# Feed-forward layers of a two-layer macaron network: outer groups of hidden chunks by token block, six gate/up buffers, one down buffer

## Chip, cores and metric

One Trainium2 chip, eight cores. Each core takes one of the eight sequences of the batch (2048 tokens of 1024 values), runs the same program on it with the same weights, and exchanges nothing with the others. The time is device microseconds of the slowest core.

## The reference

With x of shape (8, 2048, 1024), float32, and `ln` a layer norm without gain or bias:

```
def ffn(x, wg, wu, wd):            # int32 weights, scaled by 1/127
    h = silu(x @ wg.T) * (x @ wu.T)   # 1024 -> 3072
    return h @ wd.T                   # 3072 -> 1024

x = x + 0.5 * ffn(ln(x))           # FFN 0, weights of layer 0
x = x + linear_attention(ln(x))    # L0: 16 heads, softplus features, causal, output projection
x = x + 0.5 * ffn(ln(x))           # FFN 1, weights of layer 0 again
x = x + 0.5 * ffn(ln(x))           # FFN 2, weights of layer 1
x = x + softmax_attention(ln(x))   # L1: one head of width 1024, full 2048 x 2048 scores
x = x + 0.5 * ffn(ln(x))           # FFN 3, weights of layer 1 again
```

## The kernel before

The residual `R` (16 tiles of 128 tokens, float32) and the normed, transposed input `XT` (bf16) stay on the core through all six stages. All else shares one region `U`: the weights, the hidden values and the attention's work space lie at column offsets (`GU`, `HB`, `WD`, `WQ`, ...) that are reused from stage to stage. Every engine has its own program in a fixed order written out by hand; semaphores join them.

A feed-forward stage (`pe_ffn`, `act_ffn`, `dve_ffn`, with f = 0 to 3) takes the 24 hidden chunks of 128 in four groups of six. In a group, for each chunk h, for each token block b of 512 tokens, a **unit**: eight matmuls of the gate (line 184) and eight of up (line 189) into one of three PSUM pairs. ScalarE takes silu of the gate half (line 531), VectorE multiplies by the up half into the hidden buffer (line 678). After the 24 units come 16 **down tiles** (line 216): 12 matmuls each for 128 tokens, which VectorE adds to `R` (line 686). A pair is free for the third use after its own when VectorE has read it (`ffn_freed`).

The weights come by DMAs of GpSimd's queue that cast int32 to bf16: a ring of four gate/up buffers, each refilled when the four units of its chunk are done, and two down buffers (`pool_ffn`); attention weights by `pool_weight`. The queue is in order: a wait in it holds all that follows.

The norm for the next stage is made tile by tile: `dve_stats` (line 645, 651) on VectorE, `act_rs` (Ln and Exp) on ScalarE, `dve_apply` (line 658), `pe_turn` (line 150: eight transposes of 128x128), `act_xev` (line 510: copy into `XT`). In the last group of a stage, VectorE does the residual, the statistics and the apply of the tile before, for each down tile. TensorE turns tile i-3 behind down tile i; the last three tiles are turned among the next stage's first units (`LATE`). FFN 0 makes its own norms from x at the start: four tiles ahead of each of the first four units. Ahead of FFN 3 eight tiles of `80 + t` are turned, between the last scores and the last product with V (line 441), and the other eight among the first units.

At the start of FFN 1 the first down load waits for L0's last output projection (`p_wo`, line 905), at the start of FFN 3 for L1's last product and the turning of its tile 95 (`p_pv`, `p_xt`, lines 907 and 908); the gate/up chunks 1 to 3 stand behind it in the queue.

Of the kernel before, what the change touches and what calls it, by code (L numbers as in the profile page):

```python
# [27 lines left out]
UW = 54784  # L28
GU, HB, WD = 0, 24576, 36864

WQ, WK, WV, WO = 0, 8192, 16384, 24576
QT, KT, V65, KTK, AM, OTK, OT, SBD = 32768, 36864, 40960, 45120, 46144, 46912, 47936, 49984

MQ, WV1, QP, WKT, VT, WQT, BV, PTB, PP = 0, 8192, 8192, 16384, 24576, 40960, 49152, 49152, 51200

XNK, TMP = 51200, 53248


C_EPS, C_EPSA, C_BN, C_MV, C_LNV, C_RS = 0, 1, 4, 28, 36, 40
C_DEN, C_RDEN = 48, 60  # L40
C_MX, C_MM, C_MT, C_BI, C_SU, C_L, C_RL = 72, 80, 82, 84, 88, 96, 98
C_WUC, C_RT, C_BQK = 104, 128, 144
# [3 lines left out]
SEMS = ("d_c", "d_bv", "gu0", "gu1", "gu2", "gu3", "wd0", "wd1", "w_q", "w_k", "w_v", "w_o",  # L46
# [14 lines left out]
def build():  # L61
# [24 lines left out]
    SM = sb("SM", [128, 160], F32)  # L86
# [28 lines left out]
    def xn_tile(n):  # L115

        p, i = n // 16, n % 16
        if p < 5:
            return u(XNK + (n % 2) * 1024, 1024)
        return u(WKT + i * 1024, 1024) if i < 8 else u(WQT + (i - 8) * 1024, 1024)  # L120
# [5 lines left out]
    def ffn_freed(e, f, use):  # L126

        s = use - 3
        if s < 0:
            if f == 2:  # L130
                e.wait_ge(S["v_res"], 128 + s + 1)
            return
        g, r = s // 40, s % 40
        if r < 24:
            e.wait_ge(S["v_h"], 96 * f + 24 * g + r + 1)
        else:
            e.wait_ge(S["v_res"], 64 * f + 16 * g + r - 24 + 1)


    LATE = ({0: (4, 5, 6, 7), 1: (8, 9, 10, 11), 2: (12, 13, 14, 15)},  # L140
            {0: (14,), 1: (15,)}, {0: (13,), 1: (14, 15)},
            {0: (8, 9, 10), 1: (11, 12, 13), 2: (14, 15)})
# [11 lines left out]
    def late_bank(f, i):  # L154
        return 7 if f == 1 else 6 + i % 2

    def pe_ffn(e, f, last):
        p = FLN[f]
        use = 0
# [9 lines left out]
        if f == 3:  # L169
            e.wait_ge(S["x_ev"], 88)  # L170
        for g in range(4):
            for h in range(6):
                k = 24 * f + 6 * g + h
                e.wait_ge(S[f"gu{k % 4}"], 16 * (k // 4 + 1))
                for b in range(4):
                    pr = PAIR[(FSTART[f] + use) % 3]
                    w = GU + (k % 4) * 2048
                    ffn_freed(e, f, use)
                    if f == 3 and use == 2:
                        e.wait_ge(S["v_r1"], 16)  # L180
                    if g == 0 and h == 0:
                        e.wait_ge(S["x_ev"], 16 * p + 4 * b + 4)
                    for dc in range(8):
                        m = e.matmul(pr[:, 0:512], u(w + dc * 128, 128),  # L184
                                     XT[:, dc * T + b * 512:dc * T + b * 512 + 512],
                                     start=dc == 0, stop=dc == 7)
                    m.then_inc(S["p_gate"], 1)
                    for dc in range(8):
                        m = e.matmul(pr[:, 512:1024], u(w + 1024 + dc * 128, 128),  # L189
                                     XT[:, dc * T + b * 512:dc * T + b * 512 + 512],  # L190
                                     start=dc == 0, stop=dc == 7)
                    m.then_inc(S["p_u"], 1)
                    if use < 4:
                        for i in LATE[f].get(use, ()):
                            n = 16 * p + i
# [170 lines left out]
    def pe_l1(e):  # L366
# [114 lines left out]
        for t in range(8):  # L481
            if t >= 4:
                e.wait_ge(S["x_ev"], 80 + t - 3)
# [408 lines left out]
    def pool_ffn(e, f, l):  # L892
        if f == 1:
            e.wait_ge(S["p_q"], 56)
# [116 lines left out]
```

## Time and profile before

| | us |
|---|---|
| three timings | 3019.72, 3105.57, 3450.72 (median 3105.57) |
| profiled execution | 3020.54, its slowest core's span 3019.0 |
| spans of the eight cores | 3006.9 to 3019.0 |
| TensorE matmul busy | 2782.5 |
| VectorE, ScalarE busy | 1109.2, 595.0 |

The profile is of one execution, on its slowest core (core 4). Times within it are microseconds from the start of the span. "x8" is a count of instructions; a row that joins several gives the time from the first's start to the last's end. What stands in brackets behind a row is the idle time of the engine just before it and what ended it. Matmuls overlap, so their single durations are longer than the distance from one to the next.

### The profile page before, as it was taken

How to read it: one execution, taken by the hardware profiler on the slowest of the kernel's cores; microseconds unless marked ns; L12 is line 12 of the kernel's file. 1: busy time of each engine (PE TensorE's matmuls, PEld its weight loads, DVE VectorE, ACT ScalarE, POOL GpSimd, SP SyncE). 2: the span in 40 equal slices, each digit the busy share in tenths (PEclk: the TensorE clock that was granted, in tenths of full speed). 3: DMA queues.
4: the chain of work that ended last, by engine and by line, in shares of the span. 5: the costliest groups of instructions: out<-in, count | busy, mean ns of one | idle time of the engine just before them, and what ended most of it. 6: DMA issues, size and time to landing. Idle time of an engine off the chain costs nothing.

```text
span 3019.0 us, 37249 instructions; the slowest of 8 cores (3006.9 to 3019.0 us)
## 1 busy us (share of the span) xinstructions
PE 2782.5 (92%) x14216; PEld 1304.5 (43%) x14216; DVE 1109.2 (37%) x1703; ACT 595.0 (20%) x1070; POOL 71.6 (2%) x125
## 2 busy tenths in 40 slices
PE   4899999878678699999989999999989997999999
PEld 2444444444334344444444444444444443444444
DVE  3232332744544513223272332337244441323223
ACT  3201101344334210110131101012122232010110
POOL 0000000000000000000000000000000000000000
PEclk7899999988788799999999999999999998999999
DMA  6313124200000141321303022131000004230302
GB/s 162 49 21 57 18 46 70 41 16 1 1 1 8 18 81 18 53 43 20 56 18 60 15 49 49 22 63 29 1 1 1 1 8 66 39 56 15 56 15 112
DMA packets 35420, 110.01 MB, mean 36 GB/s; under 512 B 2736, under 2 KB 2864, under 8 KB 35248
## 3 DMA queue, kind: packets, MB, share of 16 engines
q0 software_dynamic: 30064, 90.19, 18.3%
q1 hardware_dynamic: 5184, 17.44, 1.6%
q8 instruction: 119, 1.95, 0.3%
q14 instruction: 53, 0.43, 0.0%
HBM read 189.41 MB, written 8.39 MB: 66 GB/s over the span
## 4 chain that ended last, share of the span: by engine, by line
PE 85%; DVE 8%; issue 4%; DMA 2%; ACT 1%; DVEq 0%; SPq 0%; POOL 0%; ACTq 0%; POOLq 0%
PE P L184 22%; PE P L189 22%; PE P L216 18%; PE P L453 4%; PE P L441 4%; PE P L298 4%; DVE SM L645 3%; PE P L234 3%; PE P L417 2%; DVE R L686 2%; PE P L306 2%; PE P L377 2%; DMA U<-gu_h 1%; PE P L395 1%; PE P L150 1%
## 5 line engine op out<-in xcount | busy, mean ns | idle before, releaser
L184 PE MATMUL P<-XT,U 128*128 128x512 bf16 x3072 | 737.0, 383 | 23.6 <-DMA U<-gu_h 16.7
L189 PE MATMUL P<-XT,U 128*128 128x512 bf16 x3072 | 730.8, 381 | 0.0
L216 PE MATMUL P<-U 128*128 128x512 bf16 x3072 | 671.5, 379 | 0.0
L678 DVE TENSOR_TENSOR U<-U,P 128x512 bf16<-128x512 bf16 x384 | 264.1, 688 | 1104.2 <-PE P L189 1099.4
L531 ACT ACTIVATE U<-P 128x512 bf16<-128x512 f32 x384 | 229.3, 597 | 1581.2 <-PE P L184 1581.1
L184 PEld LDWEIGHTS P<-XT,U 128*128 128x128 bf16 x3072 | 302.1, 99 | 391.9 <-issue 37.8
L189 PEld LDWEIGHTS P<-XT,U 128*128 128x128 bf16 x3072 | 302.2, 98 | 368.1 <-issue 9.9
L216 PEld LDWEIGHTS P<-U 128*128 128x128 bf16 x3072 | 299.1, 98 | 354.0
L686 DVE SCALAR_TENSOR_TENSOR R<-P,R 128x1024 f32<-128x1024 f32 x256 | 313.2, 1223 | 295.5 <-PE P L216 295.5
L150 PE MATMUL P<-IDN,U 128*128 128x128 bf16 x768 | 65.4, 237 | 83.7 <-DVE U L658 51.7
L645 DVE BATCH_NORM_STATS2 SM<-R 128x6 f32<-128x512 f32 x192 | 123.2, 684 | 20.8 <-DMA R<-x 15.0
L298 PE MATMUL P<-XT,U 128*128 128x512 bf16 x512 | 118.5, 390 | 0.0
L453 PE MATMUL P<-XT,U 128*128 128x512 bf16 x512 | 113.1, 379 | 3.5 <-DVE U L815 3.5
L441 PE MATMUL P<-U 128*128 128x512 bf16 x512 | 113.2, 379 | 0.0
L510 ACT ACTIVATE XT<-P 128x1024 bf16<-128x1024 bf16 x96 | 96.1, 1020 | 77.9 <-PE P L150 77.7
L901 POOL DMA_DIRECT2D U<-gu_h x96 | 51.7, 540 | 2436.9 <-PE P L189 1707.3
L150 PEld LDWEIGHTS P<-IDN,U 128*128 128x128 bf16 x768 | 51.8, 106 | 112.0 <-issue 106.6
L234 PE MATMUL P<-U 128*128 128x512 bf16 x256 | 82.6, 481 | 3.6 <-DVE R L716 1.4
L502 ACT ACTIVATE SM<-SM 128x1 f32<-128x1 f32 x96 | 28.2, 294 | 284.0 <-DVE SM L651 283.9
L658 DVE TENSOR_SCALAR U<-R,SM 128x1024 bf16<-128x1024 f32 x96 | 77.9, 811 | 9.0 <-ACT SM L505 8.3
L723 DVE TENSOR_TENSOR U<-P,MSK 128x768 bf16<-128x768 f32 (+1 forms) x48 | 41.6, 866 | 101.5 <-PE P L245 101.5
L453 PEld LDWEIGHTS P<-XT,U 128*128 128x128 bf16 x512 | 49.7, 98 | 63.7 <-issue 4.9
(84 smaller groups left out, 1284.4 us busy)
## 6 DMA issues: line engine op xcount, KB each, us to landing
U<-gu_h POOLq DMA_DIRECT2D x96, 512.0 KB, 5.3
U<-dn_h POOLq DMA_DIRECT2D x16, 1536.0 KB, 15.3
R<-x SPq DMA_DIRECT2D x16, 512.0 KB, 29.6
y<-R SPq DMA_DIRECT2D x16, 512.0 KB, 2.7
U<-wv_h POOLq DMA_DIRECT2D x2, 2048.0 KB, 25.9
U<-wk_h POOLq DMA_DIRECT2D x1, 2048.0 KB, 21.3
U<-wq_h POOLq DMA_DIRECT2D x1, 2048.0 KB, 17.6
U<-wo_h POOLq DMA_DIRECT2D x1, 2048.0 KB, 17.3
```

The source lines that it names most:

```text
L150: m = e.transpose(bank16(b)[:, c * 128:c * 128 + 128], src[:, c * 128:c * 128 + 128], IDN[:])
L184: m = e.matmul(pr[:, 0:512], u(w + dc * 128, 128), XT[:, dc * T + b * 512:dc * T + b * 512 + 512], start=dc == 0, stop=dc == 7)
L189: m = e.matmul(pr[:, 512:1024], u(w + 1024 + dc * 128, 128), XT[:, dc * T + b * 512:dc * T + b * 512 + 512], start=dc == 0, stop=dc == 7)
L216: m = e.matmul(pr[:, half * 512:half * 512 + 512], u(HB + h * 2048 + i * 128, 128), u(w, 512), start=h == 0, stop=h == 5)
L234: m = e.matmul(bank(6), u(OT + (t % 2) * 1024 + ec * 128, 128), u(WO + ec * 1024 + half * 512, 512), start=ec == 0, stop=ec == 7)
L298: m = e.matmul(bank(b), u(w + dc * 1024, 128), XT[:, dc * T + j * 512:dc * T + j * 512 + 512], start=dc == 0, stop=dc == 7)
L441: m = e.matmul(P2[:, half * 512:half * 512 + 512], u(PTB + sc * 128, 128), u(VT + sc * 1024 + half * 512, 512), start=sc == 0, stop=sc == 15)
L453: m = e.matmul(bank(b), u(QP + (j % 2) * 4096 + ec * 512 + c * 128, 128), XT[:, ec * T + b * 512:ec * T + b * 512 + 512], start=ec == 0, s ...
L531: e.activation(u(TMP + (un % 3) * 512, 512), pr[:, 0:512], AF.Silu, scale=INV127).then_inc(S["a_silu"], 1)
L645: m = e.bn_stats(sm(b + 6 * h, 6), R[:, i * D + h * 512:i * D + h * 512 + 512])
L678: e.tensor_tensor(u(HB + h * 2048 + b * 512, 512), u(TMP + (un % 3) * 512, 512), pr[:, 512:1024], op=ALU.mult).then_inc(S["v_h"], 1)
L686: e.scalar_tensor_tensor(rt, pr[:, 0:1024], S_DOWN, rt, op0=ALU.mult, op1=ALU.add).then_inc(S["v_res"], 1)
```

## The change

The work of a feed-forward stage becomes an explicit list, `ORDER`, of units (g, h, b) and down tiles (g, i), which all three engines walk.

- Group 0 runs block by block: six units (all six chunks) of token block 0, then of block 1, and so on. Groups 1 and 2 stay chunk by chunk. Group 3 runs block by block too, with the down tiles of a block behind the first unit of the next block: tiles 0 to 3, 4 to 7 and 8, 9; tiles 10 to 15 end the stage.
- Six gate/up buffers in place of four, one down buffer in place of two (`pool_group`). A chunk is refilled when the last unit that reads it in `ORDER` is done, the down buffer when all down tiles of the group before are done. The offsets of the regions differ by stage.
- The attention weights are loaded between the groups of the stage before. Ahead of FFN 1 and FFN 3 the gate/up chunks of the first group are loaded as their regions come free (chunks 0 to 3, then 4 and 5), before the down load.
- Norms: `dve_stats` follows each down tile as before. `act_rs` comes in batches behind the second unit of a block, one `dve_apply` behind each of the following units, and `pe_turn` with `act_xev` (`turned_after`) one unit later. In group 3, tiles 0 to 9 are normed and turned that way; 10 to 15 are applied and turned in the first units or matmul groups of the stage after. Eight sets of norm scalars in place of four.
- FFN 0: tiles 0 to 3 ahead of the first unit, then four tiles in each of the first three blocks of group 0. FFN 3: tiles 80 to 83 turned ahead of the last product with V, 84 to 95 in the first three blocks of group 0.

Cut to its core, the new lines and a few old ones (the old functions stand above):

```diff
-UW = 54784
-GU, HB, WD = 0, 24576, 36864
...
+UW = 54848
+GU = (0, 24576, 24576, 0)
+WD = (12288, 36864, 36864, 12288)
+HB = (18432, 0, 0, 24576)
...
+    def ffn_order():
+        for b in range(4):
+            for h in range(6):
+                yield 0, h, b
+        for i in range(NTL):
+            yield 0, i
+        for g in (1, 2):
+            for h in range(6):
+                for b in range(4):
+                    yield g, h, b
+            for i in range(NTL):
+                yield g, i
+        for b in range(4):
+            for h in range(6):
+                yield 3, h, b
+                if h == 0 and b:
+                    for i in range(4 * b - 4, 4 * b if b < 3 else 10):
+                        yield 3, i
+        for i in range(10, NTL):
+            yield 3, i
+    ORDER = tuple(ffn_order())
+    UNITS = [w for w in ORDER if len(w) == 3]
+    NUNIT = {w: i + 1 for i, w in enumerate(UNITS)}
+    LAST = [max(NUNIT[(k // 6, k % 6, b)] for b in range(4)) for k in range(24)]
...
+    def hid(f, g, h, b):
+        return HB[f] + (h * 2048 + b * 512 if g < 3 else (b % 2) * 3072 + h * 512)
+    def turned_after(f, g, h, b):
+        if g == 0 and f in (0, 3) and b < 3 and h >= 2:
+            return 16 * FLN[f] + 4 * b + 2 + h
+        if g == 3 and f < 3 and b and 2 <= h < (6 if b < 3 else 4):
+            return 16 * (FLN[f] + 1) + 4 * b - 6 + h
+        if f == 1 and g == 0 and b == 0 and h < 2:
+            return 16 * 2 + 14 + h
+        if f == 2 and g == 0 and 1 <= 6 * b + h <= 6:
+            return 16 * 3 + 9 + 6 * b + h
+        return None
...
+        for use, w in enumerate(ORDER):
+            pr = PAIR[(FSTART[f] + use) % 3]
+            g = w[0]
+            ffn_freed(e, f, use)
+            if len(w) == 3:
+                h, b = w[1], w[2]
                 k = 24 * f + 6 * g + h
...
+                c = GU[f] + (k % 6) * 2048
+                e.wait_ge(S[f"gu{k % 6}"], 16 * (k // 6 + 1))
+                if f == 3 and use == 2:
+                    e.wait_ge(S["v_r1"], 16)
+                if g == 0 and h == 0:
+                    e.wait_ge(S["x_ev"], 16 * p + 4 * b + 4)
...
+                m.then_inc(S["p_gate"], 1)
...
+                m.then_inc(S["p_u"], 1)
+                n = turned_after(f, g, h, b)
+                if n == 46:
+                    e.wait_ge(S["a_ot"], 16)
+                elif n is not None:
+                    e.wait_ge(S["x_ev"], n if n == 47 else n - 1)
+                if n is not None:
+                    pe_turn(e, n, late_bank(f, n))
+            else:
+                i, b = w[1], w[1] // 4
+                e.wait_ge(S["wd"], 16 * (4 * f + g + 1))
+                e.wait_ge(S["v_h"], 96 * f + NUNIT[(g, 5, b)])
...
                 m.then_inc(S["p_dn"], 1)
...
-                    n = 16 + 12 + g
+                if j == 0 and 1 <= g <= 6:
+                    n = 16 + 9 + g
                     e.wait_ge(S["x_ev"], n - 1)
-                    pe_turn(e, n, 6 + (12 + g) % 2)
+                    pe_turn(e, n, 6 + n % 2)
...
-            for t in {0: (13,), 1: (14, 15)}.get(i, ()):
-                e.wait_ge(S["x_ev"], 64 + t - 1)
-                pe_turn(e, 64 + t, 6 + t % 2)
+            if 1 <= i <= 6:
+                n = 64 + 9 + i
+                e.wait_ge(S["x_ev"], n - 1)
+                pe_turn(e, n, 6 + n % 2)
...
-        for t in range(8):
-            if t >= 4:
-                e.wait_ge(S["x_ev"], 80 + t - 3)
-            pe_turn(e, 80 + t, t % 4)
+        for t in range(4):
+            pe_turn(e, 80 + t, t)
...
+            e.activation(u(TMP + (un % 3) * 512, 512), pr[:, 0:512], AF.Silu,
+                         scale=INV127).then_inc(S["a_silu"], 1)
+            if f == 0 and g == 0 and h == 1 and b < 3:
+                for i in range(4 * b + 4, 4 * b + 8):
+                    act_rs(e, i)
+            if not last and g == 3 and h == 1 and b:
+                for i in range(4 * b - 4, 4 * b if b < 3 else 10):
                     act_rs(e, 16 * (p + 1) + i)
...
+            if f == 3 and g == 0 and b == 0 and h == 1:
+                act_rs(e, 95)
+            n = turned_after(f, g, h, b)
+            if n is not None:
+                act_xev(e, n, late_bank(f, n))
+        if not last:
+            for i in range(10, NTL):
+                act_rs(e, 16 * (p + 1) + i)
...
+        if f == 0:
+            for i in range(4):
+                e.wait_ge(SX[i], 16)
+                dve_stats(e, i)
+                if i:
+                    dve_apply(e, i - 1)
+            dve_apply(e, 3)
+        for use, w in enumerate(ORDER):
+            pr = PAIR[(FSTART[f] + use) % 3]
+            if len(w) == 2:
+                g, i = w
                 d = 64 * f + 16 * g + i
...
                 rt = R[:, i * D:i * D + D]
                 e.wait_ge(S["p_dn"], d + 1)
                 e.scalar_tensor_tensor(rt, pr[:, 0:1024], S_DOWN, rt, op0=ALU.mult,
...
                 if g == 3 and not last:
                     e.wait_ge(S["v_res"], d + 1)
                     dve_stats(e, 16 * (p + 1) + i)
...
+                continue
+            g, h, b = w
+            un = 96 * f + NUNIT[w]
+            if f == 0 and g == 0 and h == 0 and b < 3:
+                for i in range(4 * b + 4, 4 * b + 8):
+                    e.wait_ge(SX[i], 16)
+                    dve_stats(e, i)
+            e.wait_ge(S["p_u"], un)
+            e.wait_ge(S["a_silu"], un)
+            e.tensor_tensor(u(hid(f, g, h, b), 512), u(TMP + (un % 3) * 512, 512),
+                            pr[:, 512:1024], op=ALU.mult).then_inc(S["v_h"], 1)
+            if f == 0 and g == 0 and 1 <= h <= 4 and b < 3:
+                dve_apply(e, 4 * b + 3 + h)
+            if not last and g == 3 and b and 1 <= h <= (4 if b < 3 else 2):
+                dve_apply(e, 16 * (p + 1) + 4 * b - 5 + h)
+            if f == 2 and g == 0 and 1 <= 6 * b + h <= 4:
+                dve_apply(e, 16 * 3 + 11 + h)
+            if f == 3 and g == 0 and b == 0 and h == 2:
+                dve_apply(e, 95)
+        if not last:
+            dve_apply(e, 16 * (p + 1) + 10)
+            dve_apply(e, 16 * (p + 1) + 11)
...
+    def pool_group(e, f, g):
+        l = f // 2
+        for h in range(6):
+            k = 24 * f + 6 * g + h
+            if g:
+                e.wait_ge(S["p_u"], 96 * f + LAST[6 * g - 6 + h])
+            elif f == 1:
+                e.wait_ge(S["p_q"], 56 if h < 4 else 64)
+            elif f == 2:
+                e.wait_ge(S["p_u"], 96 + LAST[18 + h])
+            elif f == 3 and h < 4:
+                e.wait_ge(S["p_q1"], 32)
+            elif f == 3:
+                e.wait_ge(S["p_s"], 64)
+            e.dma_start(out=u(GU[f] + h * 2048, 2048), in_=gu_h[l][6 * g + h, :, :],
...
+        if g or f == 2:
+            e.wait_ge(S["p_dn"], 64 * f + 16 * g)
+        elif f == 1:
+            e.wait_ge(S["p_v"], 32)
+        elif f == 3:
+            e.wait_ge(S["p_xt"], 82)
+        e.dma_start(out=ap3(U, UW, WD[f], [[1024, 6], [1, 1024]]),
...
     def gpsimd_prog(e):
         e.memset(u(SBD, 1040), 0.0).then_inc(S["o_const"], 1)
...
+        pool_group(e, 0, 0)
+        pool_group(e, 0, 1)
         pool_weight(e, WK, "wk", "w_k")
+        pool_group(e, 0, 2)
         pool_weight(e, WV, "wv", "w_v")
+        pool_group(e, 0, 3)
+        pool_weight(e, WQ, "wq", "w_q")
         e.wait_ge(S["p_u"], 96)
...
+        pool_weight(e, WO, "wo", "w_o")
         e.wait_ge(S["p_dn"], 64)
         e.wait_ge(S["o_const"], 1)
         e.memset(ap3(U, UW, V65 + 64, [[65, 64], [1, 1]]), 1.0).then_inc(S["o_ones"], 1)
...
+        for g in range(4):
+            pool_group(e, 1, g)
+        pool_group(e, 2, 0)
+        pool_group(e, 2, 1)
+        pool_weight(e, WKT, "wkt", "w_kt")
+        pool_group(e, 2, 2)
         pool_weight(e, WV1, "wv1", "w_v1")
...
+        pool_group(e, 2, 3)
         pool_weight(e, WQT, "wqt", "w_qt")
...
+        for g in range(4):
+            pool_group(e, 3, g)
```

## Rows read from the trace of the kernel before

**Rows 1.** The page, parts 1 and 4: busy times, shares of the ending chain
```profile
PE 2782.5 (92%) x14216; PEld 1304.5 (43%) x14216; DVE 1109.2 (37%) x1703; ACT 595.0 (20%) x1070; POOL 71.6 (2%) x125
...
PE 85%; DVE 8%; issue 4%; DMA 2%; ACT 1%; DVEq 0%; SPq 0%; POOL 0%; ACTq 0%; POOLq 0%
```

**Rows 2.** Window of core 0: length; PE PEld DVE ACT POOL; PEclk; DMA; GB/s
```profile
98.00:538.00 440.00, 437.84 (x2000) 199.40 (x2039) 122.01 (x140) 54.33 (x91) 14.80 (x25) 1.00 0.28 44
```

**Rows 3.** The chain that ended last, FFN 0 group 0: start, duration, work
```profile
96.34 1.73 PE P L184 x8
...
165.40 41.44 PE P L216 x192
```

**Rows 4.** Timeline at the start: start, duration, instruction, [idle before it]
```profile
28.71 3.57 PE L184 MATMUL P<-XT,U 128*128 128x512 bf16 x8 [1.29 <-ACT XT L510]
```

**Rows 5.** DMA of x's tile 7, issued at 7.0: time to landing
```profile
DMA to landing us min/median/max: 31.7/31.7/31.7
```

**Rows 6.** First gate/up chunks 2 and 3, issued at 4.0 and 4.5: to landing
```profile
DMA to landing us min/median/max: 35.2/37.6/40.0
```

**Rows 7.** The page, part 6: DMA issues, KB each, median us to landing
```profile
U<-gu_h POOLq DMA_DIRECT2D x96, 512.0 KB, 5.3
...
U<-wk_h POOLq DMA_DIRECT2D x1, 2048.0 KB, 21.3
...
U<-wo_h POOLq DMA_DIRECT2D x1, 2048.0 KB, 17.3
```

**Rows 8.** All sixteen down loads: time to landing
```profile
DMA to landing us min/median/max: 13.6/15.3/27.0
```

**Rows 9.** The chain, end of FFN 0 into L0
```profile
538.36 2.60 PE P L216 x12
541.06 1.24 DVE R L686
...
544.04 1.21 DVE R L686
...
626.62 13.83 PE P L306 x64
```

**Rows 10.** Groups by line and form: count, busy, mean ns
```profile
L510 ACT ACTIVATE XT<-P 128x1024 bf16<-128x1024 bf16 x96 | 96.1, 1020 | 77.9 <-PE P L150 77.7 <-issue 0.2
L658 DVE TENSOR_SCALAR U<-R,SM 128x1024 bf16<-128x1024 f32 x96 | 77.9, 811 | 9.0 <-ACT SM L505 8.3
...
L502 ACT ACT_TABLE_LOAD x7 | 9.0, 1283 | 44.3 <-DVE SM L651 44.3
```

**Rows 11.** Timeline, first units of FFN 1
```profile
1062.95 3.57 PE L184 MATMUL P<-XT,U 128*128 128x512 bf16 x8 [3.81 <-DMA U<-gu_h]
```

**Rows 12.** The chain, from FFN 1 to FFN 2 and to L1
```profile
1066.52 2.71 PE P L189 x8
...
1507.80 2.60 PE P L216 x12
...
1650.60 41.44 PE P L216 x192
...
2023.56 2.60 PE P L216 x12
...
2088.14 48.35 PE P L377 x224
```

**Rows 13.** Timeline, end of L1 into FFN 3
```profile
2481.19 3.76 PE L150 MATMUL P<-IDN,U 128*128 128x128 bf16 x32 [3.76 <-ACT XT L510]
...
2498.88 1.01 PE L150 MATMUL P<-IDN,U 128*128 128x128 bf16 x8 [2.64 <-ACT XT L510]
...
2499.69 3.02 PE L184 MATMUL P<-XT,U 128*128 128x512 bf16 x8
```

**Rows 14.** The chain, FFN 3 group 0
```profile
2504.43 0.46 PE P L150 x8
...
2600.28 41.44 PE P L216 x192
```

More of the change, by code:

```diff
@@ L168, in pe_ffn @@
             e.wait_ge(S["v_sadd"], 48)
[L169 to L172, printed above, removed]
-                k = 24 * f + 6 * g + h
[L174 to L195, printed above, removed]
-                            if f == 1 and i == 14:
-                                e.wait_ge(S["a_ot"], 16)
-                            elif f == 3 and i < 10:
-                                e.wait_ge(S["a_pt"], 16)
-                                e.wait_ge(S["v_pt"], 16)
-                            elif f == 1:
-                                e.wait_ge(S["x_ev"], n)
-                            else:
-                                e.wait_ge(S["x_ev"], n - 1)
-                            pe_turn(e, n, late_bank(f, i))
-                    use += 1
-            gg = 4 * f + g
-            e.wait_ge(S[f"wd{gg % 2}"], 16 * (gg // 2 + 1))
-            for i in range(NTL):
-                pr = PAIR[(FSTART[f] + use) % 3]
-                ffn_freed(e, f, use)
-                e.wait_ge(S["v_h"], 96 * f + 24 * g + 20 + i // 4 + 1)
@@ L219, in pe_ffn @@
                 m.then_inc(S["p_dn"], 1)
-                use += 1
-                if g == 3 and not last and i >= 3:
-                    n = 16 * (p + 1) + i - 3
-                    e.wait_ge(S["x_ev"], n - 1)
-                    pe_turn(e, n, 6 + (i - 3) % 2)
     ROT6 = (2, 3, 4, 5, 0, 1)
@@ L562, in act_l0 @@
                 ln(j, g)
-                if j == 0 and g in (1, 2, 3):
-                    act_xev(e, 28 + g, 6 + g % 2)
+                if j == 0 and 1 <= g <= 6:
+                    act_xev(e, 25 + g, 6 + (25 + g) % 2)
                 if j and g == 2:
@@ L600, in act_l1 @@
     def act_l1(e):
-        act_xev(e, 64 + 13, 7)
-        act_xev(e, 64 + 14, 6)
-        act_xev(e, 64 + 15, 7)
+        for n in range(64 + 10, 64 + 16):
+            act_xev(e, n, 6 + n % 2)
         for q in range(16):
@@ L625, in act_l1 @@
             e.activation(u(PTB, 1024), bank16(6), AF.Copy).then_inc(S["a_pt"], 1)
-        for t in range(8):
-            act_xev(e, 80 + t, t % 4)
-        act_rs(e, 80 + 15)
+        for t in range(4):
+            act_xev(e, 80 + t, t)
     def scalar_prog(e):
@@ L690, in dve_ffn @@
                     dve_stats(e, 16 * (p + 1) + i)
-                    if i:
-                        dve_apply(e, 16 * (p + 1) + i - 1)
-            if g == 3 and not last:
-                dve_apply(e, 16 * (p + 1) + 15)
+                continue
+            g, h, b = w
+            un = 96 * f + NUNIT[w]
+            if f == 0 and g == 0 and h == 0 and b < 3:
[17 more added lines that the diff above has]
+            dve_apply(e, 16 * (p + 1) + 11)
     def dve_l0(e):
@@ L764, in dve_l0 @@
                 fin(j, g)
+                if j == 0 and 1 <= g <= 4:
+                    dve_apply(e, 16 + 11 + g)
                 if g == 0 and j:
```

180 lines of the change are left out of this document (64 added, 116 removed).

## The prediction

> **What bounds the kernel now.** I read first the page's shares: TensorE is busy for 2782.5 of 3019.0 us and carries 85% of the ending chain; VectorE is busy for 37%, yet carries 8% of it [rows 1]. So TensorE bounds the kernel, and there must be a few stretches in which VectorE does. The windows say where TensorE loses nothing: from 98 to 538, nearly all of FFN 0, it is never idle at a granted clock of 1.00, the full 2.4 GHz; that held on all eight cores, of which core 0 stands here [rows 2]. A time gain can therefore only come from the stage borders. The chain in order of time then gives the unit of account: 20 units run from 96.34 to 165.40 without a gap, so a **unit** costs 3.453 us, and 16 down tiles cost 41.44, 2.59 each [rows 3]; the turning of a tile costs 0.46 [rows 14]. With these I compare, border by border, what TensorE took with what its work needs. All is on core 4, the slowest.
>
> The losses: at the start, norms come four tiles at a time ahead of each of the first four units, so only from 96.34 on is TensorE fed. At the end of FFN 0, 1 and 2, VectorE takes longer per tile (residual, statistics, apply) than TensorE's 2.59 + 0.46. At the start of FFN 1 and 3, chunk 1 stands behind a down load that is issued late.
>
> **Start of FFN 0.** The first unit starts at 28.71 as now [rows 4]; what precedes it (four tiles) is unchanged. Now the down tiles of group 0 start at 165.40 [rows 3]. In the new order the six units of block 0 need only these four tiles. The first unit runs at the half clock, 3.57 + 2.71 = 6.3 us, as the unit after the wait at FFN 1 did [rows 11, 12]; TensorE is busy from then on, so the rest is taken at the full clock: 23 x 3.453 = 79.4. Twelve turnings add 5.5. The last of a block's four tiles is turned straight before the next block needs it: 1.29 us of idling, as seen behind such a copy at 28.71 [rows 4], three times, 3.9. Sum 95.1.
>
> Is the cover there? VectorE does the statistics of tiles 4 to 7 ahead of its first multiply. Tile 7 landed at 7.0 + 31.7 = 38.7 [rows 5]; its statistics and the multiply end about 41, and TensorE needs that PSUM pair at its fourth unit, 28.7 + 6.3 + 6.9 = 41.9; I add 0.5 for the tile turned then. Chunks 4 and 5 now stand ahead of the first down load in the queue. Four chunks and the down load, worth seven chunks, landed by 4.5 + 40.0 = 44.5, and the sixth equivalent by 4.0 + 35.2 = 39.2 [rows 6]; so chunk 5 lands near 39 to 40 and is wanted at 28.7 + 6.3 + 4 x 3.9 = 51. The down load, wanted at 124, has ample time. Group 0's down tiles start at 28.7 + 95.1 + 0.5 = 124.3: **gain 41.1**.
>
> **FFN 0 into L0.** From 538.36 to 626.62 + 13.83 = 640.45 it takes 102.1 us [rows 9]. The work is 41.44 of down tiles, 24 projections of 1.727 (half a unit each) and 16 turnings: 90.2. In the new last group only tiles 10 to 15 stand bare behind TensorE. VectorE's cycle without the apply is 544.04 - 541.06 = 2.98 [rows 9] against 2.59: it starts on tile 10 when that is over, 12.8 us before TensorE ends the last, and needs 6 x 2.98 = 17.9, so it is done 5.1 us after; with 0.81 for the apply [rows 10] tile 10 can be turned 6.1 after, while TensorE comes to it 3.5 after (two projections). That leaves a wait of 2.6, no more, since tiles 11 to 15 follow at one projection and one turning each. A wait of 2.64 was followed by a turning of 1.01 in place of 0.46 and a half-unit of 2.81 in place of 1.73 (3.02 against 1.89 as the timeline counts it) [rows 13], so 1.6 more at the half clock. Gain 102.1 - 90.2 - 4.2 = **7.7**; bounds 6.5 (a full clock loss of 2.8 [rows 11, 12]) and 11.9 (no wait).
>
> **FFN 1 into FFN 2.** 1507.80 to 1650.60 is 142.8 [rows 12]; the work is 41.44 + 24 x 3.453 + 16 x 0.46 = 131.6. Tile 10 is turned behind the second unit, 6.9 us after the last down tile, later than VectorE's 6.1: no wait. **Gain 11.2**. **FFN 2 into L1**: 2023.56 to 2088.14 + 48.35 = 2136.49 is 112.9 [rows 12]; the work is 41.44 + 16 x 3.453 + 7.4 = 104.1; the turning of tile 10 stands after two V tiles, again 6.9 us. **Gain 8.8**.
>
> **Start of FFN 1.** Six chunks and the down load now come during L0's last block, on projections that end long before. What goes is the wait of 3.81 for chunk 1 and the half clock after it, 3.57 + 2.71 - 3.45 = 2.8 [rows 11, 12]. **Gain 6.6**; what is late next is nothing, since tiles 46 and 47 are turned where they were.
>
> **L1 into FFN 3.** TensorE has turned four tiles at 2477.4 and then waits 3.76 for ScalarE to copy the first two of them [rows 13]. In the new order the product with V (32 matmuls, 6.9) comes there. It waits only for ScalarE's copy of the probabilities, which is in front of the two copies, at 2481.19 - 0.25 - 1.02 = 2479.9 [rows 10, 13]; so it starts at 2480.1, with 1.6 for the clock as above, and ends at 2488.6. Chunks 0 to 5 are there: 4 and 5 are freed by the last scores at 2468, and a chunk lands in 5.3 [rows 7]. Then 82.9 for 24 units, 5.5 for 12 turnings, 3.9 for three block changes: down tiles at 2580.9 in place of 2600.28 [rows 14]. **Gain 19.4**; it contains the whole wait for chunk 1 that now stands at 2512.
>
> **What is added and costs nothing.** *ScalarE* changes tables between silu and the norm's functions some 20 times more, at 1.28 us [rows 10]; a batch of four tiles with both loads takes about 5 us, and the three PSUM pairs give a unit's readers two further units, 6.9 us. Without that cover it would be 5 us for each of 13 batches. *VectorE* in a block of group 3: four cycles of 2.98 beside 10.4 us of down tiles leave it 4 us behind, and it gets that back in the five units after (3.45 each, for 0.7 and 0.81 of work). *One down buffer*: its load is issued at the end of the group before. In groups 1 and 2 it is wanted 83 us later. In group 3 it is wanted after seven units, 24.2 us. The sixteen loads took 13.6 to 27.0, median 15.3 [rows 8]; the 27.0 is the first one, amid x. In FFN 0 and 2 a 2 MB weight is issued right behind it; the load of `wk`, with another behind it, took 21.3 against 17.3 for `wo` alone [rows 7], so I take 4 more: 20 with the issue. Cover 4 us; at 27.0 it would cost 3 us twice. *Chunks of the next group*: the last is freed with the last unit (in a stage's last group, 15.5 us before its end), and wanted five units later.
>
> **Sum.** 41.1 + 7.7 + 11.2 + 8.8 + 6.6 + 19.4 = 94.8. The profiled execution took 3020.54 (span 3019.0 and 1.5 around it): 3020.5 - 94.8 = **2926 us**. This is 3.1% under that execution and 5.8% under the median of the three timings, 3105.57; the lowest of them, 3019.72, is the one that the execution stands for. About 2% is what a measurement here tells from no change.
>
> **Rivals.** *A: the first block is held by DMA* (with its clock). The engines' share of DMA is full until about 52 us, and two more chunks come in that time. For it: x's tile 7 has 1 us to spare, and a late one delays VectorE, then ScalarE's batch, then the turnings. Against: the queue's order as shown by the landings [rows 5, 6]. A delay of 5 to 9 us in each of two blocks, with 2.8 for the clock each time: about +18, 2944.
> *B: the norms stay on the path* in the three last groups: the waits at borders become waits inside the blocks (ScalarE's batch, then the multiply, then the pair). For it: VectorE's 2.98 is over 2.59, and the batches are new. Against: TensorE has three pairs of slack. If all of the 27.7 us of these three borders stays lost: 2954. This is also the case that the change does not do what it says.
> *C: slower, by the clock.* The dense work of eight cores now runs through with fewer pauses; suppose the chip then grants less clock, for the whole of it. The timings of 3105.57 and 3450.72 show that this very program can take 86 and 431 us more than in the profiled execution, which no row here explains. With the 431 on top the time is 3357; the change is nil where 94.8 of them come, some fifth. Against: stretches of 440 us without a pause on all eight cores are at 1.00 now [rows 2], and the change puts nothing denser in their place.
> The Trainium skill, "TensorE: Matmul & The Clock Gate", section "Seeing it yourself", states that a whole die goes to 13/16 of the clock (1.95 GHz) once a third core of it runs dense matmuls. By an estimate from that page some 2600 us of dense work would take 600 more, and the kernel before would already bear it. Rows 2 show 1.00 and not 0.81 in such a stretch, and the sum goes by them.
>
> **Chances and range.** The sum as it stands 0.77, A 0.09, B 0.08, C 0.04, leaving 0.02 for others. The terms' bounds move the sum by -4 (no wait and no clock loss into L0) to +12 (down load late twice, clock losses full, small waits at the block changes), so its own range is 2914 to 2938. Unpriced small gaps inside the new order can only add. Range: 2908 to 2957, which takes in A and B and leaves out C and an edge. Faster by over 2% (under 2960) has 0.90, within 2% 0.05, slower 0.05.
>
> **What the profile after would show.** Group 0's down tiles of FFN 0 start near 124; no gap at TensorE between 35 and L0 longer than 1.5 us; L0's first V projections end about 592; FFN 1's second chunk starts without a wait; the last product with V stands behind four turnings and FFN 3 straight behind it; TensorE's busy time per unit is unchanged. I am wrong if the first block has waits for chunks or x, if down tiles in group 3 wait for their weights, or if the clock in units is below 1.00.

## The result and the profile after

The change makes the kernel faster: the ratio of after to before is 0.9698, 95% interval 0.9684 to 0.9713. The profiled execution took 2928.84 us against 3020.54 (2926 forecast), its spans are 2924.9 to 2927.2. In many executions here the cores of one die run at a lower granted clock, so the spans compared below are those of cores without that ("undisturbed": a mean of 0.968 or more, where nothing else is said; the profile before, with more waits and half clock of its own, has 0.957 to 0.959).

The gain is not the same on every core. Before, the spans of cores 0, 5 and 6 were 3006.9 to 3011.0 and those of the other five 3017.7 to 3019.0. The chunk that stood behind a down load came sooner on those three: TensorE waited 1.8 to 2.2 for it in FFN 1 and 9.1 to 9.8 in FFN 3, against 2.7 to 4.1 and 11.9 to 13.1 on the others. That is 5 to 6 of the 8 to 12 us between them and core 4; where the rest lies is open. With those waits gone, all eight cores lie within 2.3. So the change is worth 81 to 84 us on three cores and 92 to 93 on five, and the time, which is the slowest core's, shows the larger figure.

The page of after, its slowest core (core 0), parts 1 and 4:

```profile
PE 2733.6 (93%) x13950; PEld 1297.5 (44%) x14216; DVE 1105.9 (38%) x1703; ACT 623.2 (21%) x1090; POOL 71.3 (2%) x125
...
PE 90%; DVE 4%; issue 3%; DMA 1%; ACT 1%; SPq 0%; DVEq 0%; ACTq 0%
```

VectorE's 8% of the ending chain are 4% now, with the same 1106 us of work (1109 in [rows 1]): what it does is the same, but beside TensorE.

For the terms I read core 4 on both sides, as the rows before are of core 4. From its timeline, its chain (start, duration, work) and the line of L0's output projections, core 4 of after: first unit; down tiles of FFN 0's group 0; V projections of L0's first block; L0's last output projections; down tiles of group 0 in FFN 1 and FFN 2; V of L1; down tiles of group 0 in FFN 3.

```profile
32.34 3.57 PE L230 MATMUL P<-XT,U 128*128 128x512 bf16 x8 [1.28 <-ACT XT L541]
...
128.56 41.44 PE P L252 x192
...
584.22 13.83 PE P L338 x64
...
L266 PE MATMUL P<-U x16: 582/631/634, 990.6 to 998.1; 128*128 128x512 bf16 x16
...
1082.56 41.44 PE P L252 x192
...
1586.99 41.44 PE P L252 x192
...
2032.71 31.08 PE P L409 x144
...
2508.50 41.44 PE P L252 x192
```

For one of these events neither the rows nor the prediction have the time before. It is here, core 4 of before, with the row of FFN 1's down tiles:

```profile
L234 PE MATMUL P<-U x64: 376/598/634, 987.8 to 1043.6; 128*128 128x512 bf16 x64
```

```profile
1134.84 41.44 PE P L216 x192
```

The start of a chain row is the event to compare, for V its end; for the output projections it is the last start in the line's row. Against these and [rows 3, 9, 12, 14] the lead of after grows like this:

| up to | before | after | lead | this term | forecast |
|---|---|---|---|---|---|
| FFN 0, group 0 down tiles | 165.4 | 128.6 | 36.8 | 36.8 | 41.1 |
| L0, first V projections done | 640.4 | 598.0 | 42.4 | 5.6 | 7.7 |
| L0, last output projection | 1043.6 | 998.1 | 45.5 | 3.1 | 0 |
| FFN 1, group 0 down tiles | 1134.8 | 1082.6 | 52.3 | 6.8 | 6.6 |
| FFN 2, group 0 down tiles | 1650.6 | 1587.0 | 63.6 | 11.3 | 11.2 |
| L1, V done | 2136.5 | 2063.8 | 72.7 | 9.1 | 8.8 |
| FFN 3, group 0 down tiles | 2600.3 | 2508.5 | 91.8 | 19.1 | 19.4 |
| end of the span | 3019.0 | 2927.2 | 91.8 | 0.0 | 0 |

Four terms are within 0.3 us. Two are smaller than forecast, and one that was not forecast makes up for half of that: by luck, as nothing in the prediction stands for it.

**The start.** VectorE on core 4 of before, the statistics of x's tile 3:

```profile
23.00 1.29 DVE L645 BATCH_NORM_STATS2 SM<-R 128x6 f32<-128x512 f32 x2 [1.42 <-DMA R<-x]
```

and on core 4 of after, tiles 3 and 7, then the second of the three changes of block (the others are at 59.82 and 107.68, with the same 1.26):

```profile
26.63 1.29 DVE L680 BATCH_NORM_STATS2 SM<-R 128x6 f32<-128x512 f32 x2 [2.49 <-DMA R<-x]
...
42.10 1.29 DVE L680 BATCH_NORM_STATS2 SM<-R 128x6 f32<-128x512 f32 x2 [1.79 <-DMA R<-x]
...
83.75 1.89 PE L230 MATMUL P<-XT,U 128*128 128x512 bf16 x8 [1.26 <-ACT XT L541]
```

Tile 3 is there 3.6 us later than before, so is the first unit (32.34 against 28.71 in [rows 4]), and tile 7 at 42.1 in place of 38.7 [rows 5]. From the first unit on, group 0 took 96.2 us, where the sum had 95.6; the three waits of 1.26 at the changes of block are as forecast.

**FFN 0 into L0.** TensorE on core 4 of after, turnings among the first projections:

```profile
553.70 0.61 PE L198 MATMUL P<-IDN,U 128*128 128x128 bf16 x8 [2.82 <-DVE U L693]
...
562.81 0.61 PE L198 MATMUL P<-IDN,U 128*128 128x128 bf16 x8 [0.68 <-DVE U L693]
...
568.07 0.61 PE L198 MATMUL P<-IDN,U 128*128 128x128 bf16 x8 [0.68 <-DVE U L693]
```

The first wait is 2.82 (2.6 forecast), but two more of 0.68 follow for VectorE's applies, which I had ruled out. The half clock stands behind the first wait, here in the half-unit at 554.15, which takes 1.89 at the full clock:

```profile
554.15 2.77 PE L330 MATMUL P<-XT,U 128*128 128x512 bf16 x8
```

All eight cores have these waits, 4.2 us together, but only cores 0, 4, 5 and 6 run at the half clock behind the first. From FFN 0's group 0 down tiles to the end of L0's first V projections the other four take 467.7 to 467.8, these 469.3 to 469.5, where the kernel before took 475.0 to 475.1 on every core. So this term is 5.6 on core 4 and 7.2 on half of the cores.

### The profile page after: what moved, and what is told of

It reads as the page before. It is cut to its first block, busy times and chain, and to the rows that moved or that the text cites. A ratio compares the mean times of both kernels' runs of the same rounds, so it can differ in the third digit from the quotient of the medians.

```text
span 2927.2 us, 37525 instructions; the slowest of 8 cores (2924.9 to 2927.2 us)
## 1 busy us (share of the span) xinstructions
PE 2733.6 (93%) x13950; PEld 1297.5 (44%) x14216; DVE 1105.9 (38%) x1703; ACT 623.2 (21%) x1090; POOL 71.3 (2%) x125
## 3 DMA queue, kind: packets, MB, share of 16 engines
q0 software_dynamic: 30064, 90.19, 19.1%
## 4 chain that ended last, share of the span: by engine, by line
PE 90%; DVE 4%; issue 3%; DMA 1%; ACT 1%; SPq 0%; DVEq 0%; ACTq 0%
PE P L235 22%; PE P L230 22%; PE P L252 22%; PE P L474 4%; PE P L486 4%; PE P L330 4%; PE P L266 3%; PE P L450 2%; PE P L338 2%; PE P L409 2%; DMA R<-x 1%; PE P L198 1%; PE P L428 1%; DVE SM L680 1%; DVE SF L798 1%
## 5 line engine op out<-in xcount | busy, mean ns | idle before, releaser
L230 PE MATMUL P<-XT,U 128*128 128x512 bf16 x3004 | 720.5, 380 | 12.4 <-ACT XT L541 8.9
L235 PE MATMUL P<-XT,U 128*128 128x512 bf16 x3009 | 720.1, 379 | 3.4
L252 PE MATMUL P<-U 128*128 128x512 bf16 x3009 | 664.3, 379 | 3.3
L235 PEld LDWEIGHTS P<-XT,U 128*128 128x128 bf16 x3072 | 300.7, 98 | 362.6 <-issue 0.4
L252 PEld LDWEIGHTS P<-U 128*128 128x128 bf16 x3072 | 300.6, 98 | 362.4
L230 PEld LDWEIGHTS P<-XT,U 128*128 128x128 bf16 x3072 | 298.1, 98 | 359.0 <-issue 12.4
L330 PE MATMUL P<-XT,U 128*128 128x512 bf16 x497 | 118.0, 392 | 1.3 <-issue 0.7
L474 PE MATMUL P<-U 128*128 128x512 bf16 x499 | 114.0, 383 | 3.7 <-ACT U L661 3.1
L486 PE MATMUL P<-XT,U 128*128 128x512 bf16 x504 | 112.4, 379 | 3.8 <-DVE U L863 3.4
L266 PE MATMUL P<-U 128*128 128x512 bf16 x243 | 75.3, 464 | 8.4 <-issue 4.0
L474 PEld LDWEIGHTS P<-U 128*128 128x128 bf16 x512 | 50.4, 99 | 64.5 <-issue 5.3
L330 PEld LDWEIGHTS P<-XT,U 128*128 128x128 bf16 x512 | 51.1, 101 | 60.7 <-issue 6.7
L486 PEld LDWEIGHTS P<-XT,U 128*128 128x128 bf16 x512 | 49.7, 98 | 63.5 <-issue 4.7
```

The lines of the kernel that those rows point to most:

```text
L230: m = e.matmul(pr[:, 0:512], u(c + dc * 128, 128), XT[:, dc * T + b * 512:dc * T + b * 512 + 512], start=dc == 0, stop=dc == 7)
L235: m = e.matmul(pr[:, 512:1024], u(c + 1024 + dc * 128, 128), XT[:, dc * T + b * 512:dc * T + b * 512 + 512], start=dc == 0, stop=dc == 7)
L252: m = e.matmul(pr[:, half * 512:half * 512 + 512], u(hid(f, g, h, b) + (i % 4) * 128, 128), u(WD[f] + h * 1024 + half * 512, 512), start=h ...
L266: m = e.matmul(bank(6), u(OT[t % 2] + ec * 128, 128), u(WO + ec * 1024 + half * 512, 512), start=ec == 0, stop=ec == 7)
L330: m = e.matmul(bank(b), u(w + dc * 1024, 128), XT[:, dc * T + j * 512:dc * T + j * 512 + 512], start=dc == 0, stop=dc == 7)
L474: m = e.matmul(P2[:, half * 512:half * 512 + 512], u(PTB + sc * 128, 128), u(VT + sc * 1024 + half * 512, 512), start=sc == 0, stop=sc == 15)
```

## Experiments

Each is an edit of the changed kernel, but for the eleventh, compared with its undisturbed spans of 2924.9 to 2927.2.

**1. Hold the chunks back until x is in.**

```diff
+            if f == 0 and g == 0 and h == 1:
+                e.wait_ge(SX[3], 16)
             e.dma_start(out=u(GU[f] + h * 2048, 2048), in_=gu_h[l][6 * g + h, :, :],
```

> The changed kernel, but GpSimd's queue issues gate/up chunks 1 to 5 and the first down load only when tile 3 of x has landed. Theory 1 (the first tiles of x came 3.6 us later than before because five gate/up chunks share the DMA engines with them): tiles 0 to 3 land by about 14 us or earlier, the first unit starts at 23 to 25 in place of 32.3, the later chunks still come in time (about 4.3 us each from 14 on, chunk 5 at about 40), and the span falls by 6 to 9 us to 2918 to 2921. Rival (the queue's order does not matter, the tiles are late for another reason such as x's own issue): first unit at 32 as now, span 2927, or longer by late chunks.

Undisturbed spans (four cores) 2916.4 to 2919.7, some 8 us less. Core 1, timeline:

```profile
17.00 3.02 POOL L956 DMA_DIRECT2D U<-gu_h  x5 [14.37 <-DMA R<-x]
...
25.01 3.57 PE L230 MATMUL P<-XT,U 128*128 128x512 bf16 x8 [1.26 <-ACT XT L541]
...
42.09 1.89 PE L230 MATMUL P<-XT,U 128*128 128x512 bf16 x8 [0.38 <-DMA U<-gu_h]
...
46.98 1.89 PE L230 MATMUL P<-XT,U 128*128 128x512 bf16 x8 [0.83 <-DMA U<-gu_h]
```

The first unit starts at 25.0 (32.2 on that core of the changed kernel), and the chunks held back cost only 0.38 and 0.83 of waiting. The tiles of x are late because of the chunks: theory 1.

**2. L0's turnings later.**

```diff
-                if j == 0 and 1 <= g <= 6:
-                    n = 16 + 9 + g
+                if j == 0 and 3 <= g <= 8:
+                    n = 16 + 7 + g
```

(and the same shift on ScalarE.)

> The changed kernel, with tiles 26 to 31 turned behind L0's projections 3 to 8 in place of 1 to 6. Theory (the border FFN 0 to L0 lost 4.2 us of waits for VectorE's apply, as the profile has it: 2.82 + 0.68 + 0.68): the waits go, span down by 3 to 5 us to 2922 to 2924, unless the half clock in L0 falls differently (another 3 us either way). Rival (softplus work on ScalarE and VectorE bounds these projections, not the turnings): the waits move to the projections, span 2926 to 2928.

2920.4 to 2923.2 on four cores, 4.3 less. The stretch from FFN 0's first down tiles to the end of the first V projections takes 464.6 or 464.7 on all four: 3.1 less on core 1 and 4.7 less on cores 0 and 6, which in the changed kernel had the half clock there. The rest of L0 is 1.9 shorter on core 1 and 1.3 longer on core 7, for no reason that the edit gives. The waits of the turnings for VectorE are gone, and 1.4 us of waits for ScalarE's copies are there in their place (core 1):

```profile
PE P L198 <- ACT XT L541: 1.4, 2, 1.1
```

**3. FFN 1's last group as before the change.** `ORDER` by stage: for f = 1 group 3 chunk by chunk, then 16 down tiles with

```diff
+                    if f in OLDEND and i:
+                        dve_apply(e, 16 * (p + 1) + i - 1)
```

and tiles 61 to 63 turned behind FFN 2's first three units.

> The changed kernel with group 3 of FFN 1 alone as before: 24 units chunk by chunk, 16 down tiles, each followed by residual, statistics and apply on VectorE, three tiles turned in FFN 2. Theory (that border's gain of 11 is all VectorE's 3.75 us per tile against TensorE's 3.05): from FFN 1's last 16 down tiles to FFN 2's group 0 down tiles again 142.8 us against 131.4, span 2938 to 2939. Rival (the gain came from group 0 of FFN 2 by block or from the earlier loads, which stay): span up by under 3.

2935.1 and 2936.5 on the two undisturbed cores, 9 to 10 more. On core 1 FFN 1's group 0 down tiles to FFN 2's take 513.4 in place of 504.4: 9.0. Core 1, waits in that border, where the changed kernel has none:

```profile
PE P L203 <- ACT XT L550: 7.0, 11, 1.5
```

ScalarE's copy of a tile stands behind the norm functions of the tile that VectorE has just done, and VectorE goes from residual to residual in 3.75 us (1499.96, 1503.71, 1507.46) with 0.24 of idling in each, against TensorE's 3.05. So its cycle sets the pace there. The order and the spreading of the norms carry this border, and the rival is out; where the other 2 of the 11 us lie is open.

**4. The old order of the queue at FFN 1 and 3.**

```diff
+            if g == 0 and h == 0 and f == 1:
+                e.wait_ge(S["p_wo"], 32)
+                down(e, f, g)
+            if g == 0 and h == 0 and f == 3:
+                e.wait_ge(S["p_pv"], 16)
+                down(e, f, g)
```

> The changed kernel with the down load of FFN 1 and of FFN 3 ahead of gate/up chunks 1 to 5 again, waiting for L0's last output projection and for L1's last product with V. Theory (a chunk behind the down load lands 17 us after it): in block order chunk 1 is wanted after one unit, so TensorE waits about 14 us for it in each stage and some 1 us more for each chunk after, with 2.8 of half clock: plus 17 to 24 for each stage, span 2961 to 2975. Rival (DMA was hidden anyway, and the gain at these stages came from the turnings): span up by under 8.

2953.8 to 2962.2 on the cores at 0.963 and more (the half clock behind the new waits is in that mean), 29 to 37 more. Core 1, waits:

```profile
PE P L230 <- DMA U<-gu_h: 28.9, 2, 14.5
```

Two waits of 14.5, and 2.8 of half clock each, are 34.5. On core 0 FFN 1 takes 98.7 from L0's last projection to its first down tiles in place of 84.3, and FFN 3, from L1's last product with V, 107.1 in place of 92.7. Less than the 17 to 24 each that I wrote, since the later chunks came in time; but a new order by blocks with the old queue would have given away a third of the gain or more.

**5. The down load of each last group 13.8 us later.**

```diff
             e.wait_ge(S["p_dn"], 64 * f + 16 * g)
+            if g == 3:
+                e.wait_ge(S["p_u"], 96 * f + 76)
```

> The changed kernel, with the down load of each group 3 issued 13.8 us later (after four units of that group). Theory (the single down buffer's load has a cover of about 24.2 us in group 3 and needs 14 to 20 of it): it now lands at about 13.8 + 15 = 29 in FFN 1 and 3 and a little later in FFN 0 and 2, where 2 MB stand behind it, so TensorE waits 4 to 9 us at the first down tile in each of the four stages, with 2.8 of half clock each; undisturbed cores at 2925 + 27 to 47 = 2952 to 2972. Rival (the load has far more cover than that, being fast when it is alone): span up by under 4.

2934.2 to 2949.1 on cores 0 to 3 (0.966 to 0.969), 9 to 23 more; both theories missed. The waits, core 1 and core 2:

```profile
PE P L252 <- DMA U<-dn_h: 7.7, 4, 3.8
```

```profile
PE P L252 <- DMA U<-dn_h: 16.4, 4, 5.6
```

The queue issues the load 14.3 us into the group, and it is wanted at 24.2: with waits of 1.2 to 5.9 it took 11 to 16. The landing of the sixteen down loads, core 1 of the changed kernel:

```profile
DMA to landing us min/median/max: 10.8/12.4/48.0
```

12.4 is the median (12.4 to 14.9 over the eight cores), 15.3 before [rows 8]. So the cover of the one down buffer is 8 to 12 us, not the 4 of the prediction, and the 2 MB behind it cost little: on core 1 FFN 0's wait was 3.8 and FFN 2's 1.6, where FFN 1's and 3's were 1.2.

**6. The down load second at the start, as before.**

```diff
+            if g == 0 and h == 0 and f == 0:
+                down(e, f, g)
```

> The changed kernel with the first down load of FFN 0 issued second, behind chunk 0, as before the change. Theory 1 (what delays x's first tiles is the kind of load that shares the engines: gate/up chunks have rows of twice the size of the down load's and take more of each engine's turn): x's tile 3 is there at 23 again and the first unit starts at 28.7 in place of 32.3. But chunk 1 lands at 34 to 35 and the others about 5 us apart, as units want them every 3.5 to 3.9, so the last ones are 2 to 5 us late and the stage gains nothing: span within 3 of 2926. Rival (the tiles are late since more bytes are asked for in all): first unit at 32 still, span 2930 or more.

2923.2 to 2925.7 on four cores: within 3 of 2926, as written. Core 3, timeline:

```profile
22.16 1.29 DVE L680 BATCH_NORM_STATS2 SM<-R 128x6 f32<-128x512 f32 x2 [0.96 <-DMA R<-x]
...
27.88 3.57 PE L230 MATMUL P<-XT,U 128*128 128x512 bf16 x8 [1.28 <-ACT XT L541]
...
38.70 1.89 PE L230 MATMUL P<-XT,U 128*128 128x512 bf16 x8 [0.85 <-DMA U<-gu_h]
...
47.92 1.89 PE L230 MATMUL P<-XT,U 128*128 128x512 bf16 x8 [0.56 <-DMA U<-gu_h]
...
52.92 1.89 PE L230 MATMUL P<-XT,U 128*128 128x512 bf16 x8 [0.94 <-DMA U<-gu_h]
```

With the same bytes in all, in another order, tile 3 is there at 22.2, and the first unit starts 4.4 us sooner than on that core of the changed kernel (32.3). Waits for chunks, 2.4 us, take half of it back, so group 0's down tiles come 1.7 sooner (126.8 against 128.5); these go again at L0, where this core has the half clock now and had none (469.5 against 467.8). So it is which load shares the engines with x, not how many bytes.

**7. FFN 3's turnings one unit earlier.**

```diff
-        if g == 0 and f in (0, 3) and b < 3 and h >= 2:
-            return 16 * FLN[f] + 4 * b + 2 + h
+        if g == 0 and f == 0 and b < 3 and h >= 2:
+            return 4 * b + 2 + h
+        if g == 0 and f == 3 and b < 3 and 1 <= h <= 4:
+            return 16 * 5 + 4 * b + 3 + h
```

> The changed kernel with the twelve turnings of FFN 3's group 0 one unit earlier (behind units 1 to 4 of a block in place of 2 to 5). Theory (at each change of block TensorE waits 1.27 for the copy of the tile just turned, three times): these three waits go, undisturbed cores 3.8 us down, 2921 to 2923. Rival (it is the chunk or the PSUM pair that is late there): no change.

2921.0 to 2922.3 on three cores, 2925.3 on one: 4 less. From 2400 to 2515 core 0 of the changed kernel waits

```profile
PE P L230 <- ACT XT L541: 3.8, 3, 1.3
PE P L474 <- ACT U L661: 3.1, 1, 3.1
```

and core 0 here has the second alone (its line numbers are two higher):

```profile
PE P L476 <- ACT U L663: 3.1, 1, 3.1
```

**8. Experiments 1, 2 and 7 together**, with tile 2 of x as the point to wait for.

> Three edits together: GpSimd's queue holds gate/up chunks 1 to 5 until tile 2 of x has landed, L0's six turnings behind projections 3 to 8, FFN 3's turnings one unit earlier. Each takes away a wait at another place, so they should add: 8 to 9 (the first alone gave 8.4), 4.3 and 3.8, together 16 to 17: undisturbed cores at 2909 to 2911, and 3.6% under the kernel before. Rival (the half clock in L0 shifts and takes some back): 2911 to 2914.

2906.7 to 2910.5 on six cores, on average 17 below the changed kernel where 8, 4 and 4 make 16: they add.

**9. Each tile's norm functions on ScalarE by themselves.**

```diff
-            if f == 0 and g == 0 and h == 1 and b < 3:
-                for i in range(4 * b + 4, 4 * b + 8):
-                    act_rs(e, i)
+            if f == 0 and g == 0 and 1 <= h <= 4 and b < 3:
+                act_rs(e, 4 * b + 3 + h)
```

(likewise in the last groups.)

> The changed kernel with ScalarE's norm functions one tile behind each of the units 1 to 4 of a block in place of four tiles behind unit 1. It has 24 more changes of the function table (48 loads of 1.28 us, 62 us of ScalarE) and in such a unit ScalarE then has 0.6 + 2.56 + 0.5 + 1.02 = 4.7 us of work against TensorE's 3.9. Theory (the three PSUM pairs cover it: ScalarE falls behind by 0.8 a unit, some 3 us in a block, under the 6.9 of cover): span up by under 3, undisturbed cores at 2925 to 2929. Rival B of the prediction (ScalarE's batches stand on the path): the more table loads, the more waits, 1 to 3 us in each of twelve blocks, span 2937 or more.

2941.9 to 2945.2 on cores 0 to 3 (0.966 to 0.968), 15 to 20 more: my theory is wrong, the rival's mechanism works here. Core 1, waits of this kernel, then of the changed kernel:

```profile
PE P L198 <- DVE U L691: 42.2, 24, 20.2
PE P L230 <- ACT XT L541: 11.5, 7, 2.1
```

```profile
PE P L198 <- DVE U L693: 32.3, 7, 19.4
PE P L230 <- ACT XT L541: 8.9, 7, 1.3
```

The turning of a tile waits 24 times in place of 7, one unit behind its apply, with one unit of time for silu, two table loads, Ln, Exp and the apply. On core 1's timeline:

```profile
474.02 1.28 ACT L533 ACT_TABLE_LOAD   x1
...
475.32 0.30 ACT L533 ACTIVATE SM<-SM 128x1 f32<-128x1 f32 x1
475.71 0.20 ACT L536 ACTIVATE SM<-SM 128x1 f32<-128x1 f32 x1
475.82 1.01 ACT L541 ACTIVATE XT<-P 128x1024 bf16<-128x1024 bf16 x1
476.09 0.81 DVE L691 TENSOR_SCALAR U<-R,SM 128x1024 bf16<-128x1024 f32 x1 [1.29 <-ACT SM L536]
...
477.05 0.61 PE L198 MATMUL P<-IDN,U 128*128 128x128 bf16 x8 [0.27 <-DVE U L691]
...
478.75 1.28 ACT L533 ACT_TABLE_LOAD   x1
```

From one such load to the next ScalarE has no pause and takes 4.73 us, against TensorE's 3.9 for a unit and a turning. The PSUM pairs cover a late silu, but nothing covers a late turning. Of core 1's 19.3 us, 8.2 are in FFN 0's group 0 (104.4 against 96.2), 4.3 in its last group, 2.8 and 2.5 at the next two borders.

**10. Experiment 8, and two tiles turned behind unit 4 in FFN 0.**

```diff
+                if f == 0 and g == 0 and b < 3 and h == 4:
+                    e.wait_ge(S["x_ev"], n)
+                    pe_turn(e, n + 1, late_bank(f, n + 1))
```

> The three edits of the combined kernel, and in FFN 0's first three blocks the last two tiles of a block turned together behind unit 4, so that the copy is done when the next block begins. Theory: the three waits of 1.26 go, undisturbed cores 3.8 us below the combined kernel, 2903 to 2907. Rival (VectorE's second apply or x's tile 7 is late, and the wait moves): 2907 to 2910.

2903.0 to 2905.7 on cores 0 to 3: another 5 less than on these cores of experiment 8 on average (2.9 to 7.3).

**11. The kernel before, once more.**

> The kernel before once more, unchanged. In its profile L0 takes 403.4 us from the end of the first V projections to the last output projection, and 398 to 400.6 in the changed kernel and all its variants, although only its first 14 us are edited. Theory (the half clock's stretches fall differently by chance): some cores or this run show 398 to 400. Rival (it comes with the kernel, as by the places of L0's buffers): 403 on every undisturbed core again.

L0, from the first V projections to the last output projection, took 403.5 and 403.6 on cores 0 to 3, which were undisturbed in that stretch, as on all eight of the profile before (403.4 to 403.6). The chance theory is wrong for the kernel before.

**12. Experiment 10 timed.**

> The last combined kernel once more, timed in rounds against the kernel before, for a ratio of whole runs: its undisturbed cores took 2903.0 to 2905.7, so 2907 for a run, 0.962 of the 3021 before (0.9698 for the changed kernel). Rival (what the cores showed does not carry over to runs): 0.965 or more.

2906.4 in the shortest execution, all eight cores at 0.969:

```profile
core 3: 2902.7 us, clock 0.969
core 4: 2904.1 us, clock 0.969
```

The ratio to the kernel before is 0.9653 with an interval of 0.9601 to 0.9706: three of its six executions took 2906.4 to 2907.0, which is 0.962 of 3020 as expected, and three 2930 to 2980. So the ratio alone does not tell it from the changed kernel's 0.9698, whose interval overlaps; the spans do, as 2902.7 to 2904.9 stand 22 us below those of the changed kernel.

## Why the prediction was right, and where its steps were not

**The account by borders held.** 94.8 us were forecast and 91.7 came (3020.54 to 2928.84). For FFN 1 into FFN 2, FFN 2 into L1 and L1 into FFN 3, 39.4 were forecast and 39.5 came on core 4. Experiment 3 shows the cause of the first of these (VectorE's cycle per tile), experiment 4 that of the queue at FFN 1 and FFN 3. That FFN 2 into L1 has the cause of the first, and that the rest of L1 into FFN 3 comes from the product with V behind four turnings, agrees with the size of the terms but was not tested by an edit. The terms hold for the slow cores: on cores 0, 5 and 6 those of the queue are smaller, as said above. The unit of 3.45 us and the granted clock of 1.00 in the dense stretches did not change, so rival C did not come about. Of the signs named ahead, the down tiles near 124 came at 128.6, the end of L0's first V projections came at 598 and not near 592, and TensorE waited for x longer than before, which was named as a sign of being wrong.

**"What precedes it is unchanged" failed** (first unit at 28.71). The order in GpSimd's queue was part of the change, and I used it for the chunks only, not for x, which shares the engines with them. That is 3.6 of the 4.3 us by which the term was too large; experiments 1 and 6 show the cause. It is rival A's place with a fifth of its price, and its mechanism in part: x was late by DMA, as A had it, but ahead of the first unit and not inside the blocks. No chunk was late, and tile 7, itself 3.4 late, still had its time because the first unit was as late.
The rows of x's tiles came 3.6 us apart before, 4.8 after, while the chunks landed every 4 to 5. The Trainium skill, "DMA: Bandwidth & Descriptors", section "Queues, rings and completion order", states that a DMA engine takes turns between its queues one packet at a time. The landings of core 4 go with that. Before, the down load had 1536 KB from chunk 0's landing at 10.9 to its own at 29.6, some 82 KB per us by estimate, beside 142 for x (512 KB in 3.6). After, a chunk had 512 KB in 4.6, 111, beside 107 for x. A chunk's rows are 2048 values long and the down load's 1024, so a turn of the one would take about twice what a turn of the other takes; but no run measured a packet, and this step is inferred.

**"That leaves a wait of 2.6, no more" failed** in the term FFN 0 into L0. VectorE has the softplus work of a projection (0.29 and 0.69) beside each apply (0.81) there, each behind a wait for ScalarE, and its cycle is up to 3.0 us against TensorE's 2.2: two waits of 0.68 came behind. The term is 5.6 in place of 7.7, below the bound of 6.5 that I gave, since that bound had one wait of 2.6 and the waits are 4.2. On the four cores without half clock there the same waits leave 7.2. Experiment 2 removes the waits and gets 3.1 to 4.7 of it back.

**The cover of the down buffer was mis-sized** on the safe side: 8 to 12 us in place of 4 (experiment 5). **The cover of ScalarE's batches** was right in its result, but the reason given (PSUM pairs) was only half of it: the chain to the turning is what matters, and one batch per block behind the second unit is what keeps it ahead (experiment 9).

**A gain that was not forecast:** 3.1 us in L0, which hides half of what the two failed steps cost. That the sum came within 3 of the measured gain is so far luck. See below.

## What to carry to other kernels

Compare, border by border, what the bound engine took with what its work needs, and write the losses as one number each; such numbers add, both in the forecast and when edits are combined (8, 4 and 4 us gave 17). When work is spread under a dense engine, look at the longest chain that ends in an instruction of that engine itself (here the turning), not at the busy shares of the helpers. And of a queue that is reordered, ask also what the other queues lose that share its engines.

## What was not expected of the hardware

From its first V projections to its last output projection L0 takes 403.4 to 403.6 us in two executions of the kernel before, on twelve cores. In the changed kernel and its variants it takes 397.7 to 401.1, wherever those V projections end between 578 and 611. The 3 us of core 4 are in its third block. The rows of the chain at V of the third and fourth blocks, before and after:

```profile
846.37 13.83 PE P L306 x64
...
958.89 13.83 PE P L306 x64
```

```profile
804.11 13.83 PE P L338 x64
...
913.27 13.83 PE P L338 x64
```

The block takes 112.5 before and 109.2 after, the two blocks ahead of it 110.4 and 109.4 or 109.5 in both. Windows over it, before and after:

```profile
846.40:958.90 112.50, 84.96 (x545) 44.44 (x544) 56.60 (x129) 41.04 (x68) 0.54 (x1) 0.80 0.03 6
```

```profile
804.10:913.30 109.20, 82.61 (x546) 43.13 (x544) 56.66 (x129) 41.03 (x68) 2.14 (x4) 0.81 0.11 16
```

The same matmuls take 84.96 and 82.61. The first output projection in it, at 875.95 and at 833.01, takes 3.60 and 2.81, so the half clock lasts longer there before; the loads in the window of after are issued only from 899.57 on. Why the stretches at the half clock fall that way is open. In the kernel before they do so on every undisturbed core, since twelve agree to 0.2; in the changed one the cores of a single execution differ, by 1.4 us, and by 3.4 in experiment 8.
